# First softmax of a two-layer attention kernel: exponentials read from PSUM with the maximum as bias

### What does this kernel compute?

```python
def cma(x1, x2, ...):                       # first layer, once with c and once with f
    q = ln(x1) @ Wq + bq
    k, v = ln(x2) @ Wk + bk, ln(x2) @ Wv + bv
    attn = softmax(einsum('bqe,bke->bqk', q, k) * scale)     # the softmax that changes
    return einsum('bqk,bke->bqe', attn, v) @ Wo + bo

r = cma(x, c, ...) + cma(x, f, ...) + x
x = ln(r) @ fc_W + fc_b + r
...
scores = einsum('bqh,bkh->bqk', Q, K) * scale                # second layer
x = x + einsum('bqk,bkh->bqh', softmax(scores), V) @ Wo + bo
```

### What was edited?

ScalarE's one exponential of 128 x 512 from `diff0` becomes eight of 128 x 64 that read the scores in PSUM, with the negated maximum as bias, and each accumulates its sum. VectorE's maximum is stored negated, and its subtraction and its sum are gone. ScalarE waits for the maximum, and for the reciprocal of the group before (which read `sum0`). TensorE's transposes into `ps_s0` wait for the exponentials of the group before, where they waited for the subtraction.

```diff
@@ ScalarE, end of the step
-                    act.wait_ge(diff0_done, g + 1)
-                    nc.scalar.activation(exp0[:, :, :], diff0[:, :, :], ACT.Exp).then_inc(exp0_done, 1)
+                    act.wait_ge(max0_done, g + 1)
+                    need(act, rsum0_done, g)
+                    for i in range(2 * PAIRS):
+                        last = nc.scalar.activation(exp0[:, i, :], ps_s0[:, i * S:(i + 1) * S], ACT.Exp,
+                                                    bias=minus_max0[:, i:i + 1], accum_out=sum0[:, i:i + 1])
+                    last.then_inc(exp0_done, 1)
@@ VectorE, start of the step
                     dve.wait_ge(exp0_done, g + 1)
-                    v.tensor_reduce(sum0[:, :], exp0[:, :, :], AX.X, ALU.add).then_inc(sum0_done, 1)
-                    dve.wait_ge(sum0_done, g + 1)
                     v.reciprocal(rsum0[:, :], sum0[:, :]).then_inc(rsum0_done, 1)
@@ VectorE, later in the step
                     dve.wait_ge(s0_made, g + 1)
-                    v.tensor_reduce(max0[:, :], ps_s0[:, :].rearrange("p (a s) -> p a s", a=2 * PAIRS), AX.X,
-                                    ALU.max).then_inc(max0_done, 1)
-                    dve.wait_ge(max0_done, g + 1)
-                    v.tensor_tensor(diff0[:, :, :], ps_s0[:, :].rearrange("p (a s) -> p a s", a=2 * PAIRS),
-                                    wide(max0[:, :], 2 * PAIRS), ALU.subtract).then_inc(diff0_done, 1)
+                    v.tensor_reduce(minus_max0[:, :], ps_s0[:, :].rearrange("p (a s) -> p a s", a=2 * PAIRS), AX.X,
+                                    ALU.max, negate=True).then_inc(max0_done, 1)
@@ TensorE, ahead of the transposes into ps_s0
                     pe.wait_ge(cfn_done, score_g + 1)
-                    need(pe, diff0_done, score_g)
+                    need(pe, exp0_done, score_g)
```

More of the change, by code:

```diff
@@ L151, in attention_kernel @@
         t0_sb = sb("t0_sb", [2 * C, PAIRS, 2, S])
-        max0 = sb("max0", [P, 2 * PAIRS])
-        diff0 = sb("diff0", [P, 2 * PAIRS, S])
+        minus_max0 = sb("minus_max0", [P, 2 * PAIRS])
         exp0 = sb("exp0", [P, 2 * PAIRS, S])
@@ L222, in attention_kernel @@
         z_done, exp0_done, exp1_done = (sem(s) for s in ("z_done", "exp0_done", "exp1_done"))
-        stats0_done, max0_done, diff0_done, sum0_done, rsum0_done, prob0_done = (
-            sem(s) for s in ("stats0_done", "max0_done", "diff0_done", "sum0_done", "rsum0_done", "prob0_done"))
+        stats0_done, max0_done, rsum0_done, prob0_done = (
+            sem(s) for s in ("stats0_done", "max0_done", "rsum0_done", "prob0_done"))
         res_done, stats1_done, s1_sums_done, s1_parts_done, s1_var_done = (
```

### What does the profiler show before the change?

One profiled execution on the slowest core, in us unless ns is written; L12 is line 12 of the kernel. 1 busy time (PEld: TensorE's weight loads), 2 busy tenths in 40 slices (PEclk: granted clock), 3 DMA queues, 4 the chain that ended last, 5 costly groups with the idle time before them and its releaser, 6 DMA issues.

```text
span 213.4 us, 6708 instructions
## 1 busy us (share of the span) xinstructions
PE 182.9 (86%) x2380; PEld 137.8 (65%) x2380; DVE 166.9 (78%) x613; ACT 141.4 (66%) x381; POOL 149.0 (70%) x267
## 2 busy tenths in 40 slices
PE   0599696989899998999899989998999999888642
PEld 0486475757677676776768676867777776576331
DVE  4673676788989898988898889889999697867412
ACT  2245672777778777786968687877787877463430
POOL 1878877979787878788888888888888881304000
PEclk9999997999999999999999999999999999999975
DMA  5540442241416060707060616152522131204011
GB/s 151 189 147 2 152 109 90 69 129 52 151 19 231 6 243 3 240 14 231 14 235 10 178 68 185 61 152 94 165 80 84 65 102 52 98 4 138 11 52 49
DMA packets 13559, 22.01 MB, mean 103 GB/s; under 512 B 1825, under 2 KB 4129, under 8 KB 13538
## 3 DMA queue, kind: packets, MB, share of 16 engines
q1 hardware_dynamic: 13538, 21.74, 31.9%
HBM read 17.54 MB, written 4.19 MB: 102 GB/s over the span
## 4 chain that ended last, share of the span: by engine, by line
PE 38%; DVE 36%; ACT 12%; issue 10%; DMA 1%; SPq 1%; DVEq 1%; ACTq 0%
ACT exp L465 10%; PE ps_s L839 8%; DVE stats L640 5%; DVE s_m L643 5%; DVE out_sb L591 5%; DVE sum L576 4%; DVE max L626 4%; DVE res_sb L636 4%; PE ps_d L740 4%; PE ps_g L825 3%; PE ps_d L758 2%; PE ps_g L751 2%; PE ps_z L784 2%; DVE minus_max L598 2%; PE ps_g L731 2%
## 5 line engine op out<-in xcount | busy, mean ns | idle before, releaser
L360 POOL TENSOR_TENSOR rstd<-st_var,minus_half 128x4 f32<-128x4 f32 (+1 forms) x32 | 42.5, 1330 | 2.2
L491 ACT ACTIVATE z_sb<-x_sb,shift,rstd 128x128 f32<-128x128 f32 x64 | 26.4, 485 | 6.9 <-POOL shift L368 6.9
L389 POOL TENSOR_TENSOR resb_sb<-res_sb,row_bias 128x512 f32<-128x512 f32 x16 | 20.3, 1272 | 13.8 <-DVE res_sb L636 13.7
L393 POOL TENSOR_TENSOR rstd<-s_var,minus_half 128x4 f32<-128x4 f32 x16 | 16.3, 1017 | 10.3 <-DVE s_var L651 10.3
L626 DVE TENSOR_REDUCE max<-ps_s 128x8 f32<-128x512 f32 x16 | 11.1, 691 | 15.2 <-PE ps_s L839 15.2
L591 DVE SCALAR_TENSOR_TENSOR out_sb<-ps_g,rsum,x_sb 128x128 f32<-128x128 f32 x64 | 17.9, 341 | 6.3 <-PE ps_g L751 6.3
L610 DVE SCALAR_TENSOR_TENSOR x_sb<-ps_d,rstd,resb_sb 128x128 f32<-128x128 f32 x64 | 17.9, 341 | 4.8 <-PE ps_d L809 4.8
L465 ACT ACTIVATE exp<-ps_s,minus_max 128x64 f32<-128x64 f32 x64 | 19.2, 314 | 3.5 <-DVE minus_max L598 2.6
L522 DVE BATCH_NORM_STATS2 stats<-cf_sb 128x6 f32<-128x64 f32 x128 | 18.7, 209 | 2.3 <-DMA cf_sb<-in_cf 2.3
L784 PE MATMUL ps_z<-zT_sb,m 128*128 128x512 f32 x32 | 18.3, 655 | 0.7 <-ACT zT_sb L442 0.7
L381 POOL TENSOR_TENSOR cfn_sb<-cf_scaled,shift 128x512 f32<-128x512 f32 x16 | 16.9, 1057 | 2.7 <-POOL cf_scaled L376 2.4
(11 more groups left out here) (141 smaller groups left out, 458.0 us busy)
## 6 DMA issues: line engine op xcount, KB each, us to landing
cf_sb<-in_cf SPq DMA_DIRECT2D x16, 256.0 KB, 2.6
x_sb<-in_x SPq DMA_DIRECT2D x16, 256.0 KB, 3.0
xres_sb<-in_x SPq DMA_DIRECT2D x16, 256.0 KB, 4.0
out<-out_sb SPq DMA_DIRECT2D x16, 256.0 KB, 3.1
ct_sb<-in_ct SPq DMA_DIRECT2D x16, 128.0 KB, 3.8
c_sb<-in_c SPq DMA_DIRECT2D x16, 128.0 KB, 3.5
w_sb<-in_w SPq DMA_DIRECT2D x1, 384.0 KB
w_score_sb<-in_w_score SPq DMA_DIRECT2D x1, 128.0 KB, 2.4
```

Source lines behind the costliest of these rows:

```text
L360: pool.tensor_tensor(rstd0[:, slot, cols], st_var[:, cols], minus_half[:, cols], ALU.pow).then_inc(st_rstd_done, 1)
L389: pool.tensor_tensor(resb_sb[:, :, :], res_sb[:, slot, :, :], row_bias[:, :].unsqueeze(1).broadcast_to([P, PAIRS, D]), ALU.add).then_inc(r ...
L491: last = nc.scalar.activation(z_sb[:, slot, p, :], x_sb[:, slot, p, :], ACT.Identity, bias=shift0[:, slot, p:p + 1], scale=rstd0[:, slot, ...
```

### How long did it take before?

| what | value |
|---|---|
| time, median of 3 runs | 218.85 us (215.91 to 219.01) |
| profiled execution, its own time | 215.23 us |
| its span | 213.4 us |
| TensorE busy | 182.9 us (86%) |
| VectorE busy | 166.9 us (78%) |
| GpSimd busy | 149.0 us (70%) |
| ScalarE busy | 141.4 us (66%) |
| chain that ended last | PE 38%, DVE 36%, ACT 12%, issue 10% |
| VectorE, subtraction (L629), 16 times | 691 ns each |
| VectorE, sum of exponentials (L576), 16 times | 682 ns each |
| ScalarE, exponential of the first softmax (L505), 16 times | 619 ns each |
| ScalarE, exponentials of the second softmax (L465), 64 times | 314 ns each, and 205 ns for each read of the accumulator |

### What did the forecast say?

No single engine was taken to bound the kernel, but a loop of waits through TensorE, ScalarE and VectorE. Terms of 3.61, 1.70, 2.4 and 5.05 us made 12.75 us a step, 24 us on some 216.5: 240 us, range 231 to 246.

### Did it help?

The kernel now needs 19.2% more time.

The changed kernel took 257.35 us (median of 10 runs, 255.45 to 258.61) against 217.8 us for the kernel before (10 runs, 214.81 to 219.68). The ratio is 1.192, with a 95% interval of 1.187 to 1.197: slower by 19%, and beyond the range of 231 to 246 us. The ratio is that of fast runs alone, since some runs of a kernel, as those of the kernel before at about 219 us, take over 1.5% more than its fastest. The profiled execution took 258.99 us, with a span of 257.2 us.

What follows compares the result with a forecast made beforehand.

Steps and rivals of the forecast that it cites:

- the direction and the loop: Slower by over 2%, chance 0.91; TensorE's transposes into ps_s0 wait for the last exponential, making a loop of 12.75 us.
- from the second softmax's transposes to t1: On TensorE, from the transposed exponentials to the t1 matmuls: 3.61 us of the loop.
- to the first exponential: From TensorE's t1 matmuls to ScalarE's first exponential, which starts only behind t1: 1.70 us of the loop.
- the eight and the signal: On ScalarE, eight short exponentials (about 2.35 us) and the signal to TensorE: 2.4 us of the loop.
- VectorE's saving: Two wide passes, 0.69 and 0.68 us per group, leave VectorE; the saving lies beside the loop and ends nothing.
- the term from the context's transposes to the next transposes of the second softmax, 5.05 us: On TensorE, the loop's last piece: 5.05 us, read from a step of the earlier trace that TensorE paced.
- the price of a step at full clock: Each step about 1.7 us over the present 11.04 us; about 14 of 16 groups pay in full, 24 us.

### Why was the prediction wrong?

**Right: the direction and the loop.** The forecast was that TensorE's transposes, which share a PSUM tile with the scores, would wait for the last of eight exponentials on ScalarE, and that this wait would close the loop of a step. The changed kernel waits there 30.1 us in 15 waits. (t1 and t0, below, are the matmuls of 128 x 512 with the folded score weights of the second and of the first layer.) The pieces of the loop came out as taken from the trace before: 3.61 us from the second softmax's transposes to t1 (forecast 3.61), 130.66 - 128.97 = 1.69 us to the first exponential (1.70), 133.25 - 130.66 = 2.59 us for the eight and the signal (2.4, the one piece of these that was short). In steps at full clock the sum was 12.92 us, forecast 12.75.

**Right: VectorE's saving buys nothing.** VectorE's share of the chain that ended last went from 36% to 2%. With one exponential of 128 x 512 from PSUM, the subtraction left out and the sum back on VectorE, the kernel took 215.95 us, 1.000 times the kernel before (0.994 to 1.006): the saved subtraction gained nothing there either. Both passes saved, without the eight exponentials, were not measured.

**Wrong: the term from the context's transposes to the next transposes of the second softmax, 5.05 us.** It was read from a step that ran at full clock, and held for every step, so that a fall of TensorE's clock was put at nothing. It measured 138.28 - 133.25 = 5.03 us in one step and 125.36 - 118.66 = 6.70 us in the step before it: the wait that the forecast saw lets TensorE's clock fall from 2.4 to 1.2 GHz (granted 0.52 over 3.56 us), and the matmuls behind it take 1.7 to 1.9 times as long. In the profiled run t0 took 1.75 us or more, against 1.02 us at full clock, in 10 of the 16 groups, of which only the first is as slow in the kernel before. With sixteen transposes whose results nothing reads put into the wait, and nothing else changed, every steady step took 12.86 us and the kernel 243.12 us. So the clock is worth 257.35 - 243.12 = 14.2 us, and 243.12 lies in the forecast range of 231 to 246 us: this term put the result outside.

The Trainium skill, page "TensorE: Matmul & The Clock Gate", section "HAM oscillation — how this bites in real kernels", describes a matmul loop in which TensorE waits for a transfer in every pass and starts each pass at the lower clock. The trace agrees in part: here TensorE waits for ScalarE, and behind successive waits of like length the granted clock was 0.52 and 1.00, so that only every second steady step was slow.

**Slightly off: the price of a step at full clock.** The forecast let 14 groups pay 1.7 us each, 24 us. With the wait filled, a step cost 12.86 - 11.04 = 1.82 us more than before, 25.5 us for 14 groups, and the kernel took 243.12 - 216.88 = 26.2 us more than the kernel before, run beside it.

**The main cause, outright:** the eight short exponentials occupy ScalarE 2.32 us a group, where one took 0.64 us, in a place where TensorE waits for them or for the copy behind them. With one exponential of 128 x 512 there instead, the kernel took 215.95 us against 257.35. Of the 40 us lost, some 26 are the longer loop and some 14 the clock that falls because TensorE idles in it. The shared tile is the smaller part of it: with the transposes in PSUM of their own a step still took 12.46 us, against 12.92 with the shared tile at full clock and 11.04 in the kernel before, as ScalarE works in order and the next thing TensorE needs, the copy of its normed and transposed text (zT), stands behind the eight.

The Trainium skill, page "ScalarE: Activation LUTs", section "What ACT_TABLE_LOAD costs", gives an activation with a per-partition bias a fixed cost of about 280 ns beside 0.833 ns per element, with back-to-back ones overlapping by about 93 ns. By that, eight of 64 elements would take an estimated 8 x (280 + 53 - 93) = 1,920 ns. The trace shows 2.32 us, with an accumulator read of about 0.2 us behind each that overlaps only in part; the measurement decides. The trace shows such a fixed cost from another side: an exponential of 64 columns took 313 ns on average, more than half of the 582 ns that one of 512 columns took without a bias. How much of the 2.32 us is due to the accumulator reads was not measured apart.

### What carries over to other kernels?

Fusing a subtraction and a sum into an activation is not free if it cuts one wide instruction into many narrow ones: count the fixed cost of each on the receiving engine, and ask what stands behind them in that engine's order. Work taken off an engine saves time only where that engine's work ends the step; here, with VectorE at 2% of the chain, that was next to nowhere. And where a forecast adds an idle stretch to TensorE, price the matmuls behind it at both clock levels: behind a wait of 1.9 us the rest of the loop cost another 1.7 us here (6.70 against 5.03).

### What was not expected of the hardware?

The clock fell in every second steady step, though all of them wait alike (1.89 us before the slow one, 1.98 us before the fast one shown above): the length of the wait alone does not tell whether the clock falls behind it. A later step was slow behind a wait of 1.98 us as well. Why it is every second step, these runs leave open. The mean granted clock of a run is a poor guide to its time: among the ten runs of the changed kernel, 255.45 us came with 0.919 and 257.46 us with 0.94. In the profiled run the mean was 0.910, while the stretch behind the wait ran at 0.52 in one step and at 1.00 in the next.
